# Reordering the first steps of a pipelined attention and expert kernel: selection loads, far keys and maxima

### Which function is being tuned?

```python
x = layernorm(h)
q, k, v = proj(Wq, bq), proj(Wk, bk), proj(Wv, bv)       # (B, 16, 256, 8)
attn = einsum('bhld,bhrd->bhlr', q, k) * scale
dist = clip(arange(L)[None] - arange(L)[:, None], -64, 8) + 64
rel = einsum('bhld,lrd->bhlr', q, dist_emb[dist]) * scale
a = softmax(attn + rel); h = h + (a @ v) @ Wo.T + bo
y = layernorm(h); logits = y @ gate_w.T; sel = argmax(logits)
for e in range(8):
    xs = y * (sigmoid(max(logits)) * (sel == e))
    out += (xs @ w_up[e].T) * silu(xs @ w_gate[e].T) @ w_down[e].T
h = h + out
```

### What was edited?

Only the first steps change.

- The load of SEL4 goes ahead of TF and BR and has a semaphore of its own. The first queries wait for SEL alone, and the first relative block waits for SEL4.
- In batch 0 the keys and far keys are selected ahead of the relative blocks, the far keys into BA in place of SC[0]; ScalarE copies the values behind the far keys. VectorE makes the table TZ ahead of its relative blocks, and GpSimd makes the third shifted block behind its cut of batch 1's projections.
- In the step with the scores of batch 1 and the maxima of batch 2, the order of TensorE begins with two maximum chunks, then alternates; the other engines' orders follow. R of batch 2 is loaded ahead of M of batch 1.

```diff
--- before.py
+++ after.py
@@ -207,6 +207,7 @@
         s_cst = sem("s_cst")
         s_wqkvo = sem("s_wqkvo")
         s_sel = sem("s_sel")
+        s_sel4 = sem("s_sel4")
         s_tab = sem("s_tab")
         s_wld = sem("s_wld")
         s_br = sem("s_br")
@@ -357,7 +358,7 @@
             return ((MX[1], MX[0]) if bt.b == 0 else (BA, BC))[half]
 
         def kf_bank(bt):
-            return SC[0] if bt.b == 0 else BB
+            return BA if bt.b == 0 else BB
 
         block = ctx.enter_context(nc.Block())
 
@@ -390,9 +391,9 @@
             sp.dma_start(I16[:], ident16).then_inc(s_cst, 16)
             load_xf(x1)
             sp.dma_start(SEL[:], sel).then_inc(s_sel, 16)
+            sp.dma_start(SEL4[:], sel4).then_inc(s_sel4, 16)
             sp.dma_start(TF[:], dist_t).then_inc(s_tab, 16)
             sp.dma_start(BR[:], b_rows).then_inc(s_br, 16)
-            sp.dma_start(SEL4[:], sel4).then_inc(s_sel, 16)
             sp.dma_start(I32[:], ident32).then_inc(s_wld, 16)
             sp.dma_start(WF[:, WGU:WALL], w_all[:, WGU:WALL]).then_inc(s_wld, 16)
             for p in range(2):
@@ -498,8 +499,8 @@
             write_queries(x2)
             load_keys(x2)
             load_z(x2)
+            load_r(x2)
             load_m(x1, range(4))
-            load_r(x2)
             load_xf(Batch(0, 4))
             load_xb(x1)
             write_keys(x3)
@@ -617,11 +618,13 @@
 
             def relative_block(bt, half, j):
 
+                if bt.b == 0 and half == 0:
+                    if j == 0:
+                        pe.wait_ge(s_sel4, 16)
+                    if j == 3:
+                        pe.wait_ge(s_qk16, 2)
                 if bt.b == 0 and half == 1:
-                    if j == 3:
-                        pe.wait_ge(s_kf, 1)
-                    else:
-                        pe.wait_ge(s_rdirect, j + 2)
+                    pe.wait_ge(s_rdirect, 1 if j == 3 else j + 2)
                 if bt.b == 1 and half == 0:
                     if j == 3:
                         pe.wait_ge(s_kf, 2)
@@ -649,8 +652,6 @@
                 if not bt.there():
                     return
                 pe.wait_ge(s_qk16, bt.count(2, 2))
-                if bt.b == 0:
-                    pe.wait_ge(s_rdirect, 1)
                 if bt.b == 1:
                     pe.wait_ge(s_rtmp, 3)
                 select(kf_bank(bt), 1, slice(2 * L, NQK), range(NG), s_self_full)
@@ -753,6 +754,7 @@
                 if bt.b == 1:
                     pe.wait_ge(s_qk, 3)
                     pe.wait_ge(s_qk16, 2)
+                    pe.wait_ge(s_kf, 1)
                 if 1 < bt.b < 4:
                     pe.wait_ge(s_m16, bt.by(-2).count(2, 1))
                 if bt.b > 3:
@@ -826,7 +828,7 @@
                 if half == 0:
                     warm_up("queries", bt)
                     if bt.b == 0:
-                        pe.wait_ge(s_sel, 32)
+                        pe.wait_ge(s_sel, 16)
                     pe.wait_ge(s_qk16, bt.count(2, 1 if bt.b == 0 else 2))
                 elif bt.b == 1:
                     pe.wait_ge(s_v, 1)
@@ -948,13 +950,13 @@
             values(x0)
             queries(x0, 0)
             queries(x0, 1)
+            keys(x0, 1)
+            keys(x0, 0)
+            keys_far(x0)
             relative_block(x0, 0, 0)
             relative_block(x0, 0, 1)
-            keys(x0, 1)
-            keys(x0, 0)
             relative_block(x0, 0, 2)
             relative_block(x0, 0, 3)
-            keys_far(x0)
             x_turn(x1)
             relative_block(x0, 1, 0)
             relative_block(x0, 1, 1)
@@ -1014,38 +1016,30 @@
             pv(x0, 0)
             pv(x0, 1)
             values(x2)
+            max_chunk(x2, 0)
+            max_chunk(x2, 1)
             score_chunk(x1, 0)
+            x_turn(x3)
             score_chunk(x1, 1)
-            x_turn(x3)
+            max_chunk(x2, 2)
             score_chunk(x1, 2)
+            project_qk(x3)
+            max_chunk(x2, 3)
             score_chunk(x1, 3)
-            max_chunk(x2, 0)
-            project_qk(x3)
+            max_chunk(x2, 4)
             project_out(x0)
-            max_chunk(x2, 1)
-            score_chunk(x1, 4)
-            max_chunk(x2, 2)
-            score_chunk(x1, 5)
-            max_chunk(x2, 3)
-            score_chunk(x1, 6)
-            max_chunk(x2, 4)
-            max_chunk(x2, 5)
-            score_chunk(x1, 7)
-            max_chunk(x2, 6)
-            max_chunk(x2, 7)
-            score_chunk(x1, 8)
-            max_chunk(x2, 8)
-            max_chunk(x2, 9)
+            for n in range(4, 9):
+                score_chunk(x1, n)
+                max_chunk(x2, n + 1)
             x2_turn(x0)
-            score_chunk(x1, 9)
-            max_chunk(x2, 10)
-            max_chunk(x2, 11)
-            score_chunk(x1, 10)
+            for n in range(9, 11):
+                score_chunk(x1, n)
+                max_chunk(x2, n + 1)
             logits(x0)
+            score_chunk(x1, 11)
             max_chunk(x2, 12)
-            score_chunk(x1, 11)
+            score_chunk(x1, 12)
             max_chunk(x2, 13)
-            score_chunk(x1, 12)
             max_chunk(x2, 14)
             score_chunk(x1, 13)
             max_chunk(x2, 15)
@@ -1366,11 +1360,11 @@
 
             turned_x1(x0)
             qk_first()
-            values(x0)
             queries(x0, 0)
             queries(x0, 1)
             keys(x0)
             keys_far(x0)
+            values(x0)
             turned_x1(x1)
             relative_block(0)
             relative_block(1)
@@ -1395,17 +1389,18 @@
                 exps(x0, n)
             values(x2)
             exps(x1, 0)
+            turned_x1(x3)
             exps(x1, 1)
-            turned_x1(x3)
             exps(x1, 2)
-            exps(x1, 3)
             qk(x3)
-            for n in range(4, 9):
+            for n in range(3, 7):
                 exps(x1, n)
             spread_queries(x3)
+            for n in range(7, 10):
+                exps(x1, n)
             turned_x2(x0)
-            for n in range(9, 12):
-                exps(x1, n)
+            exps(x1, 10)
+            exps(x1, 11)
             weight_tanh(x0)
             exps(x1, 12)
             norm1(Batch(0, 4))
@@ -1907,10 +1902,9 @@
             ln1_aggregate(x1)
             qk_rest()
             norm1(x1)
-            for k in range(4):
+            relative_table()
+            for k in range(5):
                 relative_block(k)
-            relative_table()
-            relative_block(4)
             for n in range(10):
                 maxima(x0, n)
             ln1_stats(x2)
@@ -1922,10 +1916,9 @@
             relative_block(6)
             for n in range(13, NCH):
                 maxima(x0, n)
-            maxima(x1, 0)
             max_cut(x0)
             max_scale(x0)
-            for n in range(1, 5):
+            for n in range(0, 5):
                 maxima(x1, n)
             bias_sum()
             for n in range(5, NCH):
@@ -1940,20 +1933,21 @@
             out_norm(x0)
             out_scale(x0)
             out_back(x0)
-            maxima(x2, 0)
+            for n in range(0, 5):
+                maxima(x2, n)
             attended(x0)
-            maxima(x2, 1)
+            maxima(x2, 5)
             ln2_stats(x0)
-            maxima(x2, 2)
+            maxima(x2, 6)
             ln2_aggregate(x0)
-            for n in range(3, 7):
-                maxima(x2, n)
+            maxima(x2, 7)
+            maxima(x2, 8)
             norm2(x0)
-            for n in range(7, 11):
-                maxima(x2, n)
+            maxima(x2, 9)
             ln1_stats(Batch(0, 4))
+            maxima(x2, 10)
+            ln1_aggregate(Batch(0, 4))
             maxima(x2, 11)
-            ln1_aggregate(Batch(0, 4))
             logits_max(x0)
             maxima(x2, 12)
             logits_less(x0)
@@ -2166,9 +2160,10 @@
 
             rstd1(x1)
             rows1(x1)
-            for k in range(3):
-                relative_block(k)
+            relative_block(0)
+            relative_block(1)
             qk(x1)
+            relative_block(2)
             g.memset(Z[2][:, :, :, :].rearrange("p j g l -> p (j g l)").bitcast(F32), 0.0).then_inc(s_zero, 1)
             rstd1(x2)
             relative_block(3)
```

### What did one profiled run look like?

One profiled execution on the slowest core, in us unless ns is written; L12 is line 12 of the kernel. 1 busy time (PEld: TensorE's weight loads), 2 busy tenths in 40 slices (PEclk: granted clock), 3 DMA queues, 4 the chain that ended last, 5 costly groups with the idle time before them and its releaser, 6 DMA issues.

```text
span 441.2 us, 18766 instructions
## 1 busy us (share of the span) xinstructions
PE 404.7 (92%) x7827; PEld 353.8 (80%) x7827; DVE 361.7 (82%) x966; ACT 263.5 (60%) x554; POOL 171.3 (39%) x306
## 2 busy tenths in 40 slices
PE   7798879899999999999999999999999999999755
PEld 3787768697989889897979898898979797988624
DVE  4688448789888888898898888888988988989776
ACT  7555636484856748484848567484848484556321
POOL 4469514271635435171616354351717150311010
PEclk9999989999999999999999999999999999999989
DMA  7410664939292937658392919377584829100000
GB/s 235 146 27 21 201 112 155 173 125 215 84 229 58 252 69 235 108 173 168 116 221 87 230 52 253 70 224 120 158 184 145 185 69 234 43 4 14 1 14 25
DMA packets 84276, 57.76 MB, mean 131 GB/s; under 512 B 7776, under 2 KB 76256, under 8 KB 84064
## 3 DMA queue, kind: packets, MB, share of 16 engines
q1 hardware_dynamic: 82848, 56.51, 51.3%
q10 hardware_dynamic: 1344, 0.06, 0.3%
HBM read 31.31 MB, written 24.77 MB: 127 GB/s over the span
## 4 chain that ended last, share of the span: by engine, by line
PE 55%; DVE 30%; issue 7%; ACT 5%; DMA 2%; SPq 1%; POOL 1%; DVEq 0%; POOLq 0%; ACTq 0%
DVE MXR L1703 10%; PE MX L557 9%; PE SC L557 8%; PE MX L563 6%; PE SC L563 6%; DVE XM L1853 5%; DVE MK L1841 4%; PE BA L535 3%; PE BA L537 3%; PE BA L536 3%; ACT PT L1108 2%; DVE OT L1661 2%; DVE MH L1717 2%; PE BB L535 2%; DMA SEL<-in_sel 2%
## 5 line engine op out<-in xcount | busy, mean ns | idle before, releaser
L1703 DVE TRANSPOSE_TENSOR_REDUCE MXR<-MX 128x16 f32<-128x512 f32 x256 | 176.5, 703 | 39.5 <-PE MX L563 35.5
L1108 ACT ACTIVATE PT<-SC 128x512 f32<-128x512 f32 x248 | 142.0, 600 | 34.4 <-PE SC L563 31.2
L557 PE MATMUL MX<-Z,K 128*128 128x128 f16 (+1 forms) x1056 | 103.0, 218 | 9.3 <-DVE MXR L1703 3.6
L557 PE MATMUL SC<-Z,K 128*128 128x128 f16 x992 | 96.2, 217 | 3.1 <-ACT PT L1108 2.8
L557 PEld LDWEIGHTS MX<-Z,K 128*128 128x128 f16 x1056 | 64.9, 98 | 18.1 <-DVE MXR L1703 12.0
L563 PE MATMUL MX<-R,TZ 128*128 128x64 f16 x1354 | 69.5, 192 | 0.0
L557 PEld LDWEIGHTS SC<-Z,K 128*128 128x128 f16 x992 | 62.3, 97 | 7.7 <-ACT PT L1108 6.2
L563 PE MATMUL SC<-R,TZ 128*128 128x64 f16 x1270 | 65.3, 192 | 0.0
L2040 POOL TENSOR_SCALAR OC<-OC 128x256 f16<-128x256 f32 x14 | 5.7, 404 | 135.5 <-DVE OC L1686 135.5
L563 PEld LDWEIGHTS MX<-R,TZ 128*128 128x128 f16 x1354 | 56.6, 97 | 0.0
L563 PEld LDWEIGHTS SC<-R,TZ 128*128 128x128 f16 x1270 | 53.3, 97 | 0.0
(11 more groups left out here) (281 smaller groups left out, 868.0 us busy)
## 6 DMA issues: line engine op xcount, KB each, us to landing
turned_q<-QA SPq DMA_DIRECT2D x28, 512.0 KB, 4.3
R<-turned_q SPq DMA_DIRECT2D x56, 256.0 KB, 5.7
K<-wide_k SPq DMA_DIRECT2D x14, 384.0 KB, 6.6
flat_q<-QK SPq DMA_DIRECT2D x28, 128.0 KB, 2.0
Z<-flat_q SPq DMA_DIRECT2D x56, 64.0 KB, 3.6
wide_k<-QK SPq DMA_DIRECT2D x14, 192.0 KB, 2.0
XF<-in_x SPq DMA_DIRECT2D x16, 128.0 KB, 4.9
XB<-in_x SPq DMA_DIRECT2D x16, 128.0 KB, 4.6
```

The source lines that it names most:

```text
L557: last = mm(o[:, :, split:QR], keys_of, moving[:, :, split:QR], start=g == 0 and not split, stop=g == NG - 1 and not groups, skip_group_ch ...
L1108: copy(PT[:, rt, :, QR * lb:QR * lb + QR], score_bank(bt, n)[:, :].rearrange("p (h l) -> p h l", h=NH), ACT.Exp, scale=SCALE).then_inc(s_e ...
L1703: v.tensor_reduce(MXR[:, rt, :].rearrange("p (j g b) -> p g j b", j=4, b=8)[:, :, :, lb], MX[n % 2][:, :].rearrange("p (h l) -> p h l", l= ...
```

### How fast was the old version?

| | before |
|---|---|
| time, median of 3 runs | 443.8 us (442.12 to 444.28) |
| profiled execution | 443.0 us, span 441.2 us |
| TensorE (PE) busy | 404.7 us (92%) |
| VectorE (DVE) busy | 361.7 us (82%) |
| ScalarE (ACT) busy | 263.5 us (60%) |
| GpSimd (POOL) busy | 171.3 us (39%) |
| mean granted clock | 0.992 |

### Did it help?

Change in run time: -0.72%.

| | before | changed |
|---|---|---|
| time, median of 9 runs | 443.8 us (441.56 to 445.67) | 440.31 us (439.33 to 442.77) |
| ratio | | 0.9928, 95% interval 0.9901 to 0.9955 |
| profiled execution | 443.0 us, span 441.2 us | 440.31 us, span 438.5 us |
| mean granted clock | 0.992 | 0.988 |

What follows compares the result with a forecast made beforehand. Two stretches before the TensorE-filled repeated steps were taken to matter: the wait for selections and TensorE's 2.72 us wait before batch 2's first maximum chunk. Sum: 443.8 - 2.2 - 2.2 = 439.4 us, range 437.0 to 442.6.

Steps and rivals of the forecast that it cites:

- The selections' wait is worth 1.9 to 2.5 us: Start of batch 0: queries no longer wait for the load's late half, starting some 1.9 us earlier; gain 1.9 to 2.5 us.
- The new order was counted as a plus: Before the first maximum: far keys and table precede the relative blocks, so VectorE's last work is a block; within 1.9 to 2.5 us.
- R lands about 2.4 us earlier: Before batch 2's first maximum chunk: R issued ahead of M lands, and with chunks first the maxima start, about 2.4 us earlier.
- 1.5 to 3 us of it are left, likeliest 2.2: Later step: gain left after some low clock stays and M comes late behind R; 1.5 to 3 us, likeliest 2.2.
- VectorE's sixteen maxima set the pace: Maxima of batch 2: after VectorE stands still for 3.88 us, its sixteen maxima set the pace to the stretch's end.
- part of the low clock stays: After TensorE's wait before batch 2's maxima: the wait moves ahead of the score chunks, so part of the 0.62 clock stays.
- M comes late behind R by up to 0.5 us: Later step, score chunks of batch 1: M, loaded behind R, comes late by up to 0.5 us.
- The rival in the prediction: Later step: M queues behind R's 1 MB, score chunks start late, low clock eats the first gain too; 444.5 us, no separate chance.
- The repeated steps pass an earlier start on: Repeated steps after both changed stretches: full of TensorE work, they should pass an earlier start on to the end.

### Why was the prediction right in its direction, and which of its steps missed?

Two parts of the change are told apart here. The front is everything up to the first maximum of batch 0: the own semaphore of the fourfold selections (SEL4) and the new places of far keys, table and blocks. The step is the later one, with the scores of batch 1 and the maxima of batch 2: there R of batch 2 (1 MB) is loaded ahead of M of batch 1 (four times 2 KB), and TensorE, ScalarE and VectorE have new orders. The mark of batch 3 is VectorE's first reduction behind the maxima of that batch, in the repeated steps.

**The outcome and its main cause.** 439.4 us was forecast, in a range of 437.0 to 442.6 us; 440.31 us was measured, ratio 0.9928 (0.9901 to 0.9955), or 3.2 us. The main cause is a pair in the step: R of batch 2 loaded ahead of M of batch 1, together with orders in which TensorE begins with the maximum chunks, which need R and not M. Neither does it alone. With the front's changes in place the ratios to the kernel before are 0.9983 with neither, 0.9982 with R first alone, 1.0020 with the new orders alone, and 0.9928 with both: 0.0054 of 443.8 us, 2.4 us, that only the pair brings (the intervals of 0.9982, 0.9965 to 0.9999, and of 0.9928, 0.9901 to 0.9955, don't touch). Without the front the pair brings 1.4 us (0.9968, 0.9943 to 0.9993), so how the 3.2 us divide between step and front isn't known better than that; in the profiles 1.98 us of the lead of 3.42 us at the mark of batch 3 come in the step. The queue issues the two one after the other, and the one behind lands late (M took 2.0 to 2.2 us when issued ahead of R and 3.8 to 5.4 us behind it). TensorE runs its list in order; where the first chunk in it needs the late operand, it stood still for 3.19 us (for M) or 4.45 us (for R), and the granted clock in 61 to 63 us was then 0.54 and 0.50, that is mostly at the 1.2 GHz level. With both it stood still for 1.48 us, and the clock from 57.5 to 63 us was 1.00. The Trainium skill, "DMA: Bandwidth & Descriptors", section "Queues, rings and completion order", says that on each DMA engine the descriptors of a ring are consumed in ring order; M's later landing behind R agrees.

**"The selections' wait is worth 1.9 to 2.5 us": the step that failed, by its size.** The first products with the selections waited 1.80 us for a load in two parts, of which they need only the first. The mechanism held: with the fourfold selections on a semaphore of their own, and nothing else, the kernel took 441.84 us beside 443.2 us (ratio 0.9967, 0.9944 to 0.9990), 1.5 us. But the sum took the wait in one profile, and more, for the gain at the first maximum. There the whole front gave 1.44 us in the changed kernel's profile; over six profiles with it the first maximum starts at 18.77 us in the mean, over four without it at 19.87 us, 1.1 us apart. In time the front alone is worth 0.75 us (442.96 us beside 443.46 us, ratio 0.9983, 0.9959 to 1.0006), and on top of the step 1.8 us (0.9968 to 0.9928, with intervals that overlap). Two things were missed:

- Behind the load stood something else of nearly the same length. The seventeen warming products at the start took from 5.27 to 6.77 us, in two executions of one kernel 5.59 and 6.77 us, and the first transposes started between 6.88 and 7.91 us. Where the warming products were short, the transposes waited up to 0.40 us for VectorE's normalised rows instead. Before, a late start of the transposes was free: with them at 7.91 us the first selection started at 11.83 us, with them at 6.90 us at 11.94 us, since both waited for the load. Now the selection follows them by 3.22 us in every profile with the split (6.97 to 10.19, 7.86 to 11.08). The Trainium skill, "TensorE: Matmul & The Clock Gate", section "What's actually happening", says that the number of matmuls at the low clock varies from run to run of one kernel; these two lengths of the same seventeen agree.
- The new order was counted as a plus, and isn't. The prediction read the old order as one with the table last ahead of the first maximum. The trace of the kernel before has a block there already (at 19.12 us, behind an idle 0.96 us), with the table ahead of it, so the table's place was not what the first maximum waited for. With the table first VectorE stood still for 1.67 us in front of the same block, and in one profile the table came late (a wait of 0.57 us for its load), so that the first maximum started at 18.78 us where it is 18.29 us otherwise with nearly the same start. Counted from the first transposes the old order took 11.00 us to the first maximum, the new one 11.31 us at best.

**"R lands about 2.4 us earlier": right in kind, too small.** The first maximum chunk, which waits for R, came 4.80 us earlier, of which 1.44 us are the earlier first maximum of batch 0. R's issue moved from 53.07 to 48.43 us, 4.64 us. Its place gave 2.1 us of them: M's issues, 2.42 us, are no longer ahead of it, but R then waited 0.4 us until it had been written to DRAM, from where it is loaded. The rest is that the queue came to the loads of Z ahead of it 1.83 us earlier and issued them in 2.80 us instead of 3.48 us.

**"1.5 to 3 us of it are left, likeliest 2.2": held, in part by luck.** From the first maximum of batch 0 to the mark of batch 3 the changed kernel takes 82.57 us instead of 84.55 us, 1.98 us less. By the times the step is worth 3.2 - 0.75 = 2.4 us on top of the front, and 1.4 us by itself; the difference of these two is within their intervals. Two errors offset each other in it: measured from the first maximum of batch 0, VectorE's maxima of batch 2 start 3.35 us earlier and not 2.4 us, and 1.37 us of that are lost again by the mark.

**"VectorE's sixteen maxima set the pace" and "part of the low clock stays": the first missed, the second held at another place.** VectorE starts its maxima 4.79 us earlier (63.02 to 58.23 us), yet the mark is only 3.42 us earlier. TensorE meets the transposes of the second normalisation's rows too soon: it waits 2.13 us for GpSimd, VectorE then waits 1.66 us, and the clock from 70 to 72 us is 0.50. With these transposes two chunk pairs later that wait and the low clock were gone and the stretch took 80.69 us, 1.88 us less; the time of that kernel, 440.45 us, ratio 0.9915 (0.9882 to 0.9948), doesn't separate it from the changed one.

**"M comes late behind R by up to 0.5 us": true only with the new order.** In the changed kernel the score chunk followed the maxima without a wait. With the old order the wait for M was 1.64 to 3.19 us. The rival in the prediction, that M queues behind R, the clock stays low and the gain is eaten, is what a part of the change gives: with R first and the old orders the kernel took 443.95 us without the front (ratio 1.0012, 0.9983 to 1.0041) and 443.21 us with it (0.9982), no better than the front alone. The prediction counted it as small, but didn't see that the gain hangs on the new orders.

**"The repeated steps pass an earlier start on": held in this pair of profiles.** The lead of 3.42 us at batch 3 is 3.45 us at the last batch, and 0.7 us of it went in the last steps, under a lower clock. It isn't so in every execution: in the kernel with the later transposes one repeated step took 24.91 us, where the changed kernel takes 24.25 us for the same one.

**What stays open.** Which of the new orders matters is not shown: those of TensorE, ScalarE and VectorE were only changed together. What moved the median of the kernel with R first alone to 443.95 us while its profiled executions show a good stretch (82.07 and 82.19 us) is not shown either. The long wait for M with the low clock behind it was seen in one profile, of the same step with the front's changes; there the queue had stood still 0.8 us for R's own write to DRAM, with M behind it, which varies from execution to execution. Whether the front's new orders lose 0.3 us against the split alone is only in the profiles; their ratios, 0.9983 and 0.9967, overlap.

### What carries over to other kernels?

When two loads of one queue feed one engine's list, change the order of the loads and of the list as one: either half of the pair alone gave nothing that the times show. Before a wait is priced, ask what the work behind it waited for in other executions of the same kernel, and take the gain at the next fixed mark, not at the wait. Look at what an earlier stage runs into: the first wait that was cut came back as a wait of 2.13 us ten microseconds later.

### What did the runs show of the hardware?

- A load of 2 KB issued behind 1 MB in one queue took 3.8 to 5.4 us to land (medians of six profiles), and 2.0 to 2.2 us ahead of it (five profiles).
- The write to DRAM that R is loaded back from goes out in two parts of 512 KB; the second took from 4.3 to 6.3 us to land. With R first in the queue, the two profiles where it took 5.7 us had R's issue, and M's behind it, held up by 0.8 us; at 4.7 us it was 0.4 us or nothing.
- Gaps of TensorE of 1.03 to 1.91 us at the head of this step were followed by a clock of 1.00, those of 2.38, 2.64, 2.72, 3.19 and 4.45 us by a fall to 0.50 (1.2 GHz). But in the second profile of the changed kernel with M ahead of R again, gaps of 2.59 and 2.13 us were both followed by 1.00, where the gap of 2.13 us in the changed kernel was followed by 0.50: the length of the gap alone doesn't tell it.
- In that same profile the clock was low during the products with V (0.53 from 51.9 to 55.5 us): 32 of them took 3.59 us instead of 1.93 us. The wait for R behind them was then 2.59 us, where another profile of the same kernel has 4.45 us, and the execution was the fastest of its ten (441.78 us).
- One profile and one time can mislead by 3 us here: the same kernel took 440.91 us at first sight and 443.95 us as the median of ten.
